# Two broadcast GpSimd instructions a chunk for the experts' inputs, and an earlier second gate batch

## The diff under test

GpSimd subtracts the mean and multiplies by the reciprocal root in two instructions over the whole chunk (128 partitions x 384), with the statistics broadcast over the channels, instead of four instructions over 96 channels each that do both. The inputs of chunks 4 to 7 are transposed at steps 5, 7, 8 and 10 of chunk 0 instead of 6, 8, 10 and step 0 of chunk 1; the scores follow, those of the last chunk at step 0 of chunk 1 instead of step 2. The stages of the second gate batch then take place at earlier steps of chunk 1, its transposition at step 8 instead of 11.

```diff
@@ -1757,7 +1757,7 @@
     out_v = token_pairs(out)
     BATCHES = ((0, 2), (2, CHUNKS))
 
-    names = ("ln_step", "ln_logged", "ln_guessed", "ln_newton_step", "xn_ready", "xn_pool_ready", "xT_ps",
+    names = ("ln_step", "ln_logged", "ln_guessed", "ln_newton_step", "xn_ready", "xn_part", "xn_pool_ready", "xT_ps",
              "xhi_ready", "xlo_ready",
              "scores", "gate_step", "rank_step", "gate_exp", "gates_ready", "gates_T_ps", "gates_T_ready", "gates_stored",
              "hidden_ps", "hidden_hi", "hidden_lo", "hidden_used",
@@ -1769,14 +1769,12 @@
 
 
     def inputs_at(c, m):
-        if is_chunk(c, 0) and m in (2, 4, 6, 8, 10):
-            return 1 + m // 2
+        return {2: 2, 4: 3, 5: 4, 7: 5, 8: 6, 10: 7}.get(m) if is_chunk(c, 0) else None
+
+    def gates_at(c, m):
+        if is_chunk(c, 0):
+            return {4: 2, 5: 3, 7: 4, 8: 5, 10: 6}.get(m)
         return 7 if is_chunk(c, 1) and m == 0 else None
-
-    def gates_at(c, m):
-        if is_chunk(c, 0) and m in (4, 6, 8, 10):
-            return m // 2
-        return {0: 6, 2: 7}.get(m) if is_chunk(c, 1) else None
 
     def pe_inputs(pe, c):
 
@@ -1857,7 +1855,7 @@
                 pe_second(pe, c - 1, NH + m - LAG)
             if m == 4 and not is_chunk(c, 0):
                 pe_output(pe, c - 1, 1 - k)
-            if is_chunk(c, 1) and m == 11:
+            if is_chunk(c, 1) and m == 8:
                 pe_gates_T(pe, 1)
 
     def act_inputs(act, c):
@@ -1882,7 +1880,7 @@
             nc.scalar.activation(hidden_hi[m % HBUF][:], h_bank[m % HBUF], ACT.Gelu).then_inc(q["hidden_hi"], 1)
             if inputs_at(c, m) is not None:
                 act_inputs(act, inputs_at(c, m))
-            if is_chunk(c, 1) and m == 3:
+            if is_chunk(c, 1) and m == 2:
                 act_gate(act, 1)
 
     def normalise(eng, vector, c, done):
@@ -1891,6 +1889,16 @@
             last = vector.tensor_scalar(xn[c % 2][:, j, 0:C], x_all[:, u, :], s["ln_mean"][:, u:u + 1],
                                         s["ln_rstd"][:, u:u + 1], ALU.subtract, ALU.mult)
         last.then_inc(done, 1)
+
+    def pool_normalise(pool, c):
+
+        u = slice(CT * c, CT * (c + 1))
+        to = xn[c % 2][:, :, 0:C]
+        nc.gpsimd.tensor_tensor(to, x_all[:, u, :], s["ln_mean"][:, u, None].to_broadcast([P, CT, C]),
+                                ALU.subtract).then_inc(q["xn_part"], 1)
+        pool.wait_ge(q["xn_part"], c - 1)
+        nc.gpsimd.tensor_tensor(to, to, s["ln_rstd"][:, u, None].to_broadcast([P, CT, C]),
+                                ALU.mult).then_inc(q["xn_pool_ready"], 1)
 
     def dve_inputs(v, c):
         v.wait_ge(q["xhi_ready"], c + 1)
@@ -2036,16 +2044,16 @@
                 if m == 5:
                     norm_root(v, s, q, 1)
             if is_chunk(c, 1):
+                if m == 1:
+                    dve_gates(v, 1)
                 if m == 3:
-                    dve_gates(v, 1)
+                    dve_compare(v, 1)
                 if m == 5:
-                    dve_compare(v, 1)
-                if m == 8:
                     dve_rank(v, 1)
                     dve_select(v, 1)
-                if m == 9:
+                if m == 6:
                     dve_renormalise(v, 1)
-                if m == 11:
+                if m == 8:
                     dve_gates_T(v, 1)
 
     def chunks(eng, step):
@@ -2065,8 +2073,7 @@
             if CT * (c + 1) > NORM_PARTS[0][1]:
                 pool.wait_ge(q["ln_newton_step"], 6)
             pool.wait_ge(q["xT_ps"], c - 1)
-            normalise(pool, nc.gpsimd, c, q["xn_pool_ready"])
-            pool.wait_ge(q["xn_pool_ready"], c - 1)
+            pool_normalise(pool, c)
         count_above(pool, nc.gpsimd, 1)
 
     def store_gates(sp, batch):
```

## What the kernel has to compute

```python
def _ln_t(v, eps=1e-05):
    m = jnp.mean(v, axis=-1, keepdims=True)
    s = jnp.var(v, axis=-1, keepdims=True)
    return (v - m) / jnp.sqrt(s + eps)

def _L1_ffn_ref(x, gate_w, gate_b, w1, b1, w2, b2):
    scores = jnp.einsum('bsd,de->bse', x, gate_w) + gate_b
    probs = jax.nn.softmax(scores, axis=-1)
    topk_vals, topk_idx = jax.lax.top_k(probs, TOP_K)
    mask = jnp.sum(jax.nn.one_hot(topk_idx, NUM_EXPERTS, dtype=probs.dtype), axis=-2)
    masked = probs * mask
    masked = masked / (jnp.sum(masked, axis=-1, keepdims=True) + 1e-09)
    h = gelu(jnp.einsum('bsd,edh->ebsh', x, w1) + b1[:, None, None, :], approximate=False)
    y = jnp.einsum('ebsh,ehd->ebsd', h, w2) + b2[:, None, None, :]
    return jnp.einsum('bse,ebsd->bsd', masked, y)

t = t + _L1_ffn_ref(_ln_t(t), ...)
```

## Where the time went without the edit

| what | value |
|---|---|
| median of 3 runs | 415.88 us |
| the profiled execution's own time | 415.08 us |
| its span | 413.3 us |
| TensorE (PE) matmul busy | 364.0 us (88%) |
| VectorE (DVE) busy | 302.5 us (73%) |
| ScalarE (ACT) busy | 278.4 us (67%) |
| GpSimd (POOL) busy | 138.8 us (34%) |
| granted TensorE clock, mean | 0.977 |
| GpSimd's normalise, L1891, 24 instructions of 128x96 | 22.3 us, mean 940 ns |
| shortest, median and longest of these | 676, 688, 2449 ns |
| VectorE's other accumulates (L1996) from 284 to 314 us | 0.68 us each |
| chain that ended last | PE 62%, DVE 17%, ACT 10%, issue 6%, DMA 4% |

### Its profile

The page is one execution under the profiler, slowest core; times in us unless marked ns, Lnnn a source line. Parts: engine busy times, 40 slices in busy tenths (PEclk is TensorE's granted clock), DMA queues, the critical chain, the costliest instruction groups (busy, mean ns, idle before and its releaser), DMA issues.

```text
span 413.3 us, 14640 instructions
## 1 busy us (share of the span) xinstructions
PE 364.0 (88%) x5454; PEld 264.0 (64%) x5454; DVE 302.5 (73%) x748; ACT 278.4 (67%) x647; POOL 138.8 (34%) x327
## 2 busy tenths in 40 slices
PE   3757899999999886889898978799999999999995
PEld 1434567666666665666676656688567777777773
DVE  1985888888888855776667784767787777777775
ACT  1465876676767544777777766576876777777773
POOL 8024335445354232656655552890200000000000
PEclk9977999999999998999999998999999999999999
DMA  7125221222212233353343330230023032130300
GB/s 216 33 65 135 61 60 42 57 57 57 58 41 66 47 42 40 60 79 69 64 76 66 68 60 2 74 82 1 21 67 109 2 96 59 37 95 0 95 19 19
DMA packets 58982, 24.77 MB, mean 60 GB/s; under 512 B 53299, under 2 KB 57801, under 8 KB 58182
## 3 DMA queue, kind: packets, MB, share of 16 engines
q1 hardware_dynamic: 58586, 24.19, 26.6%
q0 software_dynamic: 96, 0.07, 0.2%
q10 hardware_dynamic: 268, 0.08, 0.1%
HBM read 10.06 MB, written 1.68 MB: 28 GB/s over the span
## 4 chain that ended last, share of the span: by engine, by line
PE 62%; DVE 17%; ACT 10%; issue 6%; DMA 4%; ACTq 0%; DVEq 0%; POOL 0%
PE image_banks L1235 5%; PE score_banks L1829 5%; PE score_banks L1826 4%; PE score_banks L1827 4%; PE image_banks L662 4%; PE score_banks L721 3%; PE score_banks L1815 3%; DVE negmax L852 3%; PE score_banks L1816 3%; PE score_banks L1817 3%; PE bank L1280 2%; ACT vals L1334 2%; PE bank L756 2%; PE bank L739 2%; PE score_banks L688 2%
## 5 line engine op out<-in xcount | busy, mean ns | idle before, releaser
L1978 DVE TENSOR_TENSOR hidden_lo<-hidden,hidden_hi 128x512 fp32r<-128x512 f32 x96 | 65.6, 685 | 20.3 <-ACT hidden_hi L1882 20.2
L1880 ACT ACTIVATE hidden<-score_banks 128x512 f32<-128x512 f32 x64 | 38.3, 598 | 23.3 <-PE score_banks L1817 17.9
L1829 PE MATMUL score_banks<-hidden_lo,w_hi 128*96 128x512 f32 x96 | 38.7, 403 | 2.0 <-DVE hidden_lo L1978 2.0
L956 POOL TENSOR_TENSOR stack<-qk,ones 128x192 f16<-128x192 f32 x32 | 16.4, 513 | 71.0 <-DVE qk L893 70.1
L1826 PE MATMUL score_banks<-hidden_hi,w_hi 128*96 128x512 f32 x96 | 38.6, 402 | 0.6 <-ACT hidden_hi L1882 0.6
L1827 PE MATMUL score_banks<-hidden_hi,w_lo 128*96 128x512 f32 x96 | 38.2, 398 | 0.0
L1882 ACT ACTIVATE hidden_hi<-score_banks 128x512 fp32r<-128x512 f32 x64 | 38.0, 593 | 0.0
L852 DVE TENSOR_REDUCE negmax<-score_banks 128x12 bf16<-128x768 f32 x32 | 30.4, 950 | 2.3 <-PE score_banks L688 1.5
L808 ACT ACTIVATE probsT<-score_banks 128x384 f32<-128x384 f32 x32 | 15.6, 489 | 22.8 <-PE score_banks L721 22.8
L1880 ACT ACTIVATE hidden<-bank 128x512 f32<-128x512 f32 x32 | 19.1, 598 | 15.4 <-PE bank L1817 13.7
L721 PE MATMUL score_banks<-perm,probs 128*128 128x128 f32 x192 | 28.6, 286 | 0.0
(11 more groups left out here) (214 smaller groups left out, 962.0 us busy)
## 6 DMA issues: line engine op xcount, KB each, us to landing
xT_all<-gate_scratch SPq DMA_DIRECT2D x8, 768.0 KB, 5.0
x_all<-in_x SPq DMA_DIRECT2D x4, 384.0 KB, 7.5
out<-moe_final SPq DMA_DIRECT2D x8, 192.0 KB, 2.0
qkT<-stack SPq DMA_TRANSPOSE x64, 2.8
w<-in_w SPq DMA_DIRECT2D x1, 579.0 KB
w<-in_w SPq DMA_DIRECT2D x1, 576.0 KB, 6.2
w_qkv<-in_w_qkv SPq DMA_DIRECT2D x2, 144.0 KB, 6.9
perm<-in_permutations SPq DMA_DIRECT2D x1, 256.0 KB, 2.9
```

Of the source, the lines that this page charges most:

```text
L1829: last = pe.matmul(y, w2_hi[:, m, :], hidden_lo[m % HBUF][:], start=False, stop=(i == HC - 1))
L1880: nc.scalar.activation(hidden[m % 2][:], h_bank[m % HBUF], ACT.Gelu)
L1978: v.tensor_tensor(hidden_lo[m % HBUF][:], hidden[m % 2][:], hidden_hi[m % HBUF][:], ALU.subtract).then_inc(q["hidden_lo"], 1)
```

## Measured

New time over old: 1.0119, so slower.

| what | before | after |
|---|---|---|
| median, 10 runs each, same chip | 419.03 us | 421.48 us |
| range of these runs | 413.08 to 420.07 us | 417.99 to 425.62 us |
| ratio of the times, 95% interval | | 1.0119 [1.0066, 1.0171] |
| profiled execution, and its span | 415.08, 413.3 us | 419.95, 418.2 us |
| mean granted clock of the recorded executions | 0.963 (61, taken beside the experiments) | 0.964 (12) |

The change made the kernel slower, by 2.45 us (0.6%) between the medians and by 1.2% in the ratio. The ratio leaves out runs over 1.5% above the fastest of their kernel, five of the ten before and one of the ten after, so that it is larger than the 0.8% between the means of all ten.

A forecast was written before the change was run, and what follows sets the result against it. It took TensorE as the limit where the change acts, and summed 415.9 us before, minus 0.9 for waits removed, plus 0.5 for VectorE held up by GpSimd, to 415.5 us, range 413.3 to 417.6.

The forecast's parts named there:

- the time before: Starting point of the forecast's sum for the whole kernel: 415.9 us before the change.
- some of the 0.40 us lost at 299.76 us may go too: TensorE's loss at 299.76 us might partly vanish, within a total gain of about 0.9 us.
- the wait that goes is worth 0.65 us: Copying second-batch gates at step 8 ends VectorE's 2.16 us wait for chunk 2's gates; TensorE gains 0.65 us.
- asking for chunks one step apart: Transposing chunks 4 and 5 one step apart instead of two may cost TensorE some tenths of a microsecond.
- VectorE held up beside GpSimd's new instructions: Eight instructions of chunks 4 to 7, during chunk 0, take 3 to 4 us from VectorE; TensorE feels about 0.5.
- The strongest way to slower: GpSimd's two-tensor instructions delay VectorE, each of four chunks stalling TensorE 1 us: about 419 us; slower by over 1%, 0.08.

## Review

### Why the prediction was wrong

It forecast 415.5 us, no change; the measured medians are 421.48 us after and 419.03 before, and the ratio is 1.0119 [1.0066, 1.0171]. The change costs time at three places of the experts' part and gains at one. The largest cost that a run ties to the change is the exponential of the second gate batch, which moved from step 3 of chunk 1 to step 2 together with the two table loads of ScalarE around it. With it alone back at step 3, the stretch from chunk 0's output transposes to chunk 1's fell from 21.49 to 19.49 us, where the kernel before needed 20.26.

- **Too low from the start: the time before.** The sum began at 415.9 us, the median of three executions; the median of ten was 419.03 us. That is 3.1 of the 6.0 us by which the forecast missed, and has nothing to do with the change.
- **Failed: "some of the 0.40 us lost at 299.76 us may go too".** The forecast took some 0.25 us off for this wait of TensorE, and counted the moved gate stages as a gain only. It said nothing of the table loads, 1.28 us each, that move with the exponential. At step 2 VectorE had nothing left to do beside them and idled 2.81 us; then the gates' comparison, the counts on GpSimd, a weighing and two low parts came at once, and TensorE waited 1.32 and 0.84 us for low parts (the remainders of the split hidden values). Chunk 1 took 1.23 us more instead of less. With the two counts taken from GpSimd and given to VectorE the first wait was even longer, 1.74 us, so that GpSimd holding VectorE up is not the whole reason; with the loads one step later the stretch took 19.49 us, since comparison, counts and weighing all found room beside them. The Trainium skill, "ScalarE: Activation LUTs", section "What ACT_TABLE_LOAD costs", gives about 1283 ns for a load, which the trace's 1.28 us confirms. The drain of about 1380 ns that the Trainium skill adds there for each switch is not in this trace, where the load starts 0.02 us after the GELU ahead of it ends, and the exponential 0.01 us after the load.
- **Right mechanism, a number right by luck: the wait that goes is worth 0.65 us.** VectorE no longer waits 2.16 us for chunk 2's spread gates, and the stretch from chunk 1's output to chunk 2's fell by 0.63 us (17.77 to 17.14), with the new order alone too (17.16). But the forecast added 0.65 from two waits of TensorE, 0.40 and 0.25 us, and the second did not go: 0.25 us ahead of the gates' transpose stand in the kernel after as well, at 303.76 us. The 0.40 alone was worth the 0.63, because a recorded wait counts from the end of the matmul ahead. In the kernel before, the waiting matmul started 0.80 us behind that one, where 0.23 us is usual.
- **Named, but left out of the sum: asking for chunks one step apart "may even cost it some tenths".** In the profile of the kernel after it was 0.55 us (25.05 instead of 24.50 us from the first scores behind the first gates to chunk 0's output). At full clock it was 1.07 and 1.06 us in two runs. TensorE stood waiting twice in each: 0.43 us for chunk 4 where that was held back until the first gates were made, or 0.42 us for VectorE's split where products filled TensorE's wait for these gates, and then 0.25 us for the split before chunk 6. The one bank for the transposes is not yet split when the next chunk asks for it.
- **Right mechanism, wrong place: VectorE held up beside GpSimd's new instructions.** The prediction spread 3 to 4 us of delay over the first chunk's steps, and charged TensorE 0.5 us. From 270 to 287 us VectorE was in fact busy for 11.77 us, where it had been 12.63. The pair of instructions took some 1.7 us instead of the 2.67 assumed, and what hurt was chunk 4's pair at 262.6 to 264.5 us, on the chain that makes the first batch's gates: two VectorE instructions of 0.28 and 0.23 us took 0.60 and 0.63, each ending just behind a GpSimd instruction, and TensorE waited 2.56 us instead of 1.83. With the new instructions alone, in the old order, the wait was again 2.56 us and the ratio 1.0064 [1.0019, 1.0110]; with chunk 4 held back there until the gates were made it was 1.71 us and the ratio 1.0020 [0.9963, 1.0077]. The intervals overlap, so it is the waits that tell the two apart.
- **Not in the sum: the clock.** Behind the 2.56 us wait the matmuls of the profiled execution took 0.63 us instead of 0.40, and from the first gates' transpose to the next scores it needed 3.53 us instead of 1.95. That is 1.58 us of its loss; with the new instructions alone, at half clock too, the same way took 3.43 us. All four profiles with this wait show the half clock within about 1 us of its end, but so does one with a wait of 1.78 us, and the mean granted clock of all recorded executions is 0.964 after and 0.963 before. That the wait brings the clock down is therefore not shown.

The strongest way to slower was named by its mechanism, VectorE held up by GpSimd's two-tensor instructions, but as a stall in each of four chunks; it was one stall, and other costs beside it. In the two profiled executions the runs tie 0.73 (the collision, 2.56 - 1.83) + 0.55 (order) + 1.23 (chunk 1) - 0.63 (chunk 2) = 1.88 us to the change. The half clock adds 1.58 us, for which this is open. Together this is 3.5 us of the 4.9 us by which the spans differ. Of the rest, 0.81 us arose before any changed instruction, and 0.6 us between 244 and 260 us, where the kernel after ran at half clock from 244 to 248 us and the kernel before did not; this was not tried by itself.

### What to carry to other kernels

Before a function that needs another table is moved on ScalarE, look what the engine behind it can do during the two loads: the hole is worth something only where that engine still has work in its program order ahead of its wait. Moving GpSimd's work into fewer, longer instructions can help GpSimd and still lose; look for the short VectorE instructions with two SBUF inputs that run at that moment on the path that TensorE waits for. And in a kernel whose executions spread by 7 us, compare stretches between the same events of two traces before you believe either span.

### What the runs showed of the hardware

- GpSimd's broadcast instructions of 128x384 took 0.83 us where nothing stood in their way, two for one chunk 1.7 us; four 128x96 instructions of the old form, which do both operations at once, took 2.69 to 2.77 us free and 4.4 us beside VectorE's gate work. The counts, 128x384 too but of operands with more dimensions, took 1.01 and 1.00 us with the exponential back at step 3, where VectorE was idle most of that time, and 1.39 and 1.34 us beside a busy VectorE.
- A VectorE instruction with two inputs of eight elements a partition took 0.63 us behind one of GpSimd's broadcast instructions, 0.17 us with GpSimd idle, and 0.19 to 0.23 us beside the old form. Why the old form, on the same data, held it up by less than 0.1 us was not tried.
- GpSimd's second instruction for chunk 4, held until the gates were made, took 2.10 us beside VectorE's splits, in both runs that held it: the delay goes both ways.
- A wait of TensorE recorded as 0.40 us cost some 0.6 us: matmuls of 0.40 us follow each other every 0.23 us at full clock, and the one that waited started 0.80 us behind the one ahead.
